# Decoder layer on one core: the attention stage's loop over batches written out

### What does this kernel compute?

```python
def reference(x, ctx_1024, ...):
    x = _layernorm(x + _L0_attn_ref(x, Wqkv, bqkv, Wo, bo))      # 16 heads of 32, causal, ALiBi distances
    x = _layernorm(x + _L0_xattn_ref(x, ctx_1024, Wq, bq, Wk, bk))
    x = _layernorm(x + _L0_ffn_ref(x, Wg, ..., bsd))             # 2 rounds of 6 of 8 experts and 2 shared
    return x

# _L0_attn_ref
scores = jnp.einsum('bhid,bhjd->bhij', q, k) * scale + alibi_causal_bias(s, NUM_HEADS)
out = jnp.einsum('bhij,bhjd->bhid', jax.nn.softmax(scores, axis=-1), v)
return out.transpose(0, 2, 1, 3).reshape(b, s, 512) @ Wo + bo

# _L0_xattn_ref
query = jnp.einsum('bnc,dc->bnd', ctx, Wq) + bq
key = jnp.einsum('bnc,dc->bnd', ctx, Wk) + bk
return jnp.einsum('bln,bmn->blm', x, jax.nn.softmax(jnp.einsum('bnd,bmd->bnm', query, key), axis=-1))
```

### Which lines change?

On each of the five engines (GpSimd is `pool`, SyncE is `sp`) the loop over batches 0 to 2 in the attention stage becomes a loop of Python, which writes the body out three times with the batch as a number. The instructions and their order within a batch stay; what a wait compares with and the addresses in DRAM become constants. The loop of the feed-forward stage stays.

```diff
@@ sync @@
-            with sp.Fori(0, B - 1) as i:
+            for i in range(B - 1):
                 entry(i, False)
             entry(B - 1, True)
@@ gpsimd @@
-            with pool.Fori(0, B - 1) as i:
+            for i in range(B - 1):
                 entry(i, False)
             entry(B - 1, True)
@@ scalar @@
-            with act.Fori(0, B - 1) as i:
+            for i in range(B - 1):
                 entry(i, False)
             entry(B - 1, True)
@@ tensor @@
-            with pe.Fori(0, B - 1) as i:
+            for i in range(B - 1):
                 entry(i, False)
             entry(B - 1, True)
@@ vector @@
-            with dve.Fori(0, B - 1) as i:
+            for i in range(B - 1):
                 entry(i, False)
             entry(B - 1, True)
```

### What did one profiled run look like?

One profiled execution on the slowest core, in us unless ns is written; L12 is line 12 of the kernel. 1 busy time (PEld: TensorE's weight loads), 2 busy tenths in 40 slices (PEclk: granted clock), 3 DMA queues, 4 the chain that ended last, 5 costly groups with the idle time before them and its releaser, 6 DMA issues.

```text
span 1534.8 us, 21156 instructions
## 1 busy us (share of the span) xinstructions
PE 1423.7 (93%) x6904; PEld 1140.1 (74%) x6904; DVE 900.1 (59%) x1993; ACT 511.4 (33%) x1142; POOL 225.5 (15%) x242
## 2 busy tenths in 40 slices
PE   7889989888988668999999999999999999999996
PEld 5668767776876557878887887887887887887885
DVE  5766576476577578845555545556454556544555
ACT  2772684285286121222112113122122212112221
POOL 2222123022222069800000000000000000000000
PEclk9999999999999879999999999999999999999998
DMA  7704722750670033200020000011000002000001
GB/s 259 190 19 124 234 69 74 215 137 28 185 213 1 28 96 94 82 0 1 1 85 27 1 1 1 1 69 44 1 0 1 1 1 98 28 0 1 1 0 42
DMA packets 41311, 94.02 MB, mean 61 GB/s; under 512 B 4945, under 2 KB 10833, under 8 KB 38769
## 3 DMA queue, kind: packets, MB, share of 16 engines
q1 hardware_dynamic: 41200, 92.68, 20.1%
HBM read 61.21 MB, written 31.46 MB: 60 GB/s over the span
## 4 chain that ended last, share of the span: by engine, by line
PE 57%; DVE 5%; issue 2%; ACT 1%; DMA 0%; POOL 0%; SPq 0%; DVEq 0%; ACTq 0%; POOLq 0%
PE acc L1326 22%; PE ring L1248 21%; PE ring L1308 11%; PE ring L1347 1%; PE ring L1290 1%; DVE h_hi L1441 1%; PE acc L1375 0%; DVE stats L1513 0%; DVE h_lo L1442 0%; DVE stage L1511 0%; ACT h L1227 0%; DVE g_lo L1463 0%; DVE h L1456 0%; DVE g_hi L1462 0%; PE acc L1336 0%
## 5 line engine op out<-in xcount | busy, mean ns | idle before, releaser
L1235 ACT ACTIVATE ring<-ring,b_sw 128x512 f32<-128x512 f32 x128 | 84.2, 663 | 384.7 <-PE ring L1308 384.6
L1248 PE MATMUL ring<-x_parts_hi,w_up_hi 128*128 128x512 f32 x512 | 201.5, 393 | 0.4 <-issue 0.4
L1248 PE MATMUL ring<-x_parts_hi,w_up_lo 128*128 128x512 f32 x512 | 199.9, 390 | 0.0
L1248 PE MATMUL ring<-x_parts_lo,w_up_hi 128*128 128x512 f32 x512 | 199.7, 390 | 0.0
L1227 ACT ACTIVATE h<-ring,b_up 128x512 f32<-128x512 f32 x128 | 88.2, 690 | 257.2 <-PE ring L1248 229.4
L476 ACT ACTIVATE a_probs<-a_probs,a_ntop 128x512 f32<-128x512 f32 (+3 forms) x256 | 141.1, 555 | 32.2 <-DVE a_ntop L813 22.8
L1450 DVE TENSOR_TENSOR h<-h,ring 128x512 f32<-128x512 f32 x96 | 61.7, 684 | 148.9 <-PE ring L1290 148.9
L809 DVE CUSTOM_DVE_ANT_0 a_probs<-a_s,a_dist 128x512 f32<-128x512 f32 (+3 forms) x256 | 110.3, 487 | 59.3 <-PE a_s L663 51.7
L1441 DVE CAST h_hi<-h 128x512 fp32r<-128x512 f32 x128 | 61.0, 477 | 132.1 <-ACT h L1227 126.4
L1203 POOL TENSOR_SCALAR rstd<-mv 128x1 f32<-128x1 f32 x16 | 4.2, 264 | 867.8 <-DVE mv L1515 867.8
L1456 DVE TENSOR_TENSOR h<-h,ring 128x512 f32<-128x512 f32 x128 | 87.5, 683 | 73.5 <-ACT ring L1235 73.5
(11 more groups left out here) (236 smaller groups left out, 2821.8 us busy)
## 6 DMA issues: line engine op xcount, KB each, us to landing
qk_parts<-a_nat SPq DMA_DIRECT2D x32, 512.0 KB, 3.2
a_stack_q<-qk_parts SPq DMA_DIRECT2D x48, 256.0 KB, 5.0
a_stack_k<-qk_parts SPq DMA_DIRECT2D x48, 256.0 KB, 6.4
a_probs_t<-in_xt SPq DMA_DIRECT2D x4, 1024.0 KB, 4.8
a_x<-in_x SPq DMA_DIRECT2D x4, 1024.0 KB, 8.4
x_rows<-a_x SPq DMA_DIRECT2D x16, 256.0 KB, 6.1
stage<-x_rows SPq DMA_DIRECT2D x14, 256.0 KB, 2.8
out_rows<-stage SPq DMA_DIRECT2D x14, 256.0 KB, 2.0
```

What stands on the lines that cost most here:

```text
L1235: act.activation(z[:], z[:], ACT.Silu, bias=b_sw[:, sw_of(u), m:m + 1]).then_inc(s_silu, 1)
L1248: mm = pe.matmul(out, lhs, rhs, start=(n == 0), stop=(n == len(pairs) - 1))
```

### How long did it take before?

| | |
|---|---|
| median of 3 runs | 1536.47 us (1535.61 to 1540.4) |
| the profiled execution | 1536.59 us, its span 1534.8 us |
| instructions in the profile | 21156 |
| TensorE (PE) busy | 1423.7 us, 93% |
| VectorE (DVE) busy | 900.1 us, 59% |
| ScalarE (ACT) busy | 511.4 us, 33% |
| GpSimd (POOL) busy | 225.5 us, 15% |

### What did the forecast say?

TensorE, busy 93% of the span, was taken as the bound. Removing both jumps back was to gain 7.5 to 12.3 us, taken as 9: 1536.5 - 9 = 1527.5, rounded to 1528 us, range 1522 to 1534 us.

### Faster or slower?

The kernel needs nearly the same time, 0.46% less.

The changed kernel took 1529.84 us, median of 6 runs (1526.03 to 1535.16), against 1536.47 us before (1535.61 to 1540.4 in the same comparison): ratio 0.9954, 95% interval 0.9933 to 0.9975. In a second comparison it was 1529.33 against 1537.34 us, ratio 0.9942 (0.9929 to 0.9955). So the gain is 6.6 to 8.0 us.

The account below looks back on a forecast made before the run.

Parts of the forecast that it names:

- The jump back is what differs: Heads of batches 1 and 2: ScalarE idle 3.48 and 5.92 us before its first exponential, 1.76 us in the written-out batch.
- TensorE restarts on a lower clock: Heads of a looped batch: after standing 5.23 us for ScalarE's copy of a projection, TensorE restarts on a lower clock.
- Constants give nothing inside a batch: Inside a batch: matmuls per head otherwise keep their pace, so nothing expected from waits and addresses as constants.
- Nothing in the feed-forward stage: Feed-forward stage: no gain expected there.
- The size: between 7.5 and 12.3 us, taken as 9: Batches 1 and 2: gain from removing both jumps back, 7.5 to 12.3 us by the batch compared with, taken as 9.
- The upper bound: Batches 1 and 2 each come to the last batch's 58.1 us: gain 4.2 + 8.1 = 12.3 us.
- The lower bound of 7.5 us: Batches 1 and 2 only come to batch 0's 60.5 us: gain 1.8 + 5.7 = 7.5 us.
- The strongest other side: Batches 0 to 2: fetching three times the code, ten stops of 1.3 us give about 1541 us; slower by over 0.3%: 0.05.

### Why was the prediction right?

**The main cause.** In the kernel before, at each of the two jumps back to the loop's head, ScalarE and VectorE stood still, and TensorE ran dry behind them: the branch and the first instruction behind it lie 3.9 and 6.4 us apart on ScalarE, 3.3 and about 3 us on VectorE. The reading, argued below, is that the instructions there had to be fetched. In the profiled execution TensorE's wait for the first copied projection was 2.79 us in batch 1 and 5.23 us in batch 2 against 1.07 us each in the written-out kernel: 1.7 + 4.2 = 5.9 us. After the longer wait TensorE also restarted on a lower clock (one matmul per 0.43 us for 0.23; the granted clock is 0.50 from 299.0 to 304.4 us). Timeline of TensorE in the kernel before, the projection of 12 matmuls behind that wait and the scores after it:

```profile
301.38 0.63 PE L588 MATMUL a_proj<-a_xt_lo,a_w_qkv_hi 128*128 128x512 f32 x1
...
303.94 0.63 PE L588 MATMUL a_proj<-a_xt_lo,a_w_qkv_hi 128*128 128x512 f32 x1
304.37 0.43 PE L588 MATMUL a_proj<-a_xt_hi,a_w_qkv_lo 128*128 128x512 f32 x1
...
305.33 0.81 PE L663 MATMUL a_s<-a_stack_k,a_stack_q 96*128 96x512 f32 x4
```

From its first matmul at 300.79 to the scores at 305.33 us it took 4.5 us, written out (a second profiled run) 2.85 us:

```profile
289.92 0.50 PE L588 MATMUL a_proj<-a_xt_hi,a_w_qkv_hi 128*128 128x512 f32 x1 [1.06 <-ACT a_raw L453]
...
292.77 0.80 PE L663 MATMUL a_s<-a_stack_k,a_stack_q 96*128 96x512 f32 x4
```

That is 1.7 us more. Together 7.6 us, and the kernel gained 6.6 us in one comparison and 8.0 us in the other.

That it is neither the jump itself nor the registers is shown by a kernel with all five loops kept and one instruction more at the top of each pass, BRANCH_PREFETCH_HINT in the profile: same registers, same jumps, yet ScalarE's first instruction came 0.2 us after each branch, and TensorE's waits at the starts were 1.06 us in both batches. Batch 2 of it:

```profile
289.83 0.50 PE L588 MATMUL a_proj<-a_xt_hi,a_w_qkv_hi 128*128 128x512 f32 x1 [1.06 <-ACT a_raw L453]
```

That it is the fetch is inferred, from the DMA record above all: behind both jumps of the kernel before, ScalarE goes on 1.7 us after an instruction packet of 8 KB starts (at 167.7 and 296.1 us, its first exponentials at 169.40 and 297.78 us). And where the waits are gone the packets are too: from 2 us before to 7 us after the first scores 1 in each batch with the hint, for 5 and 4.

**Step by step.** The loss by the 10th head, used below, is how much later VectorE ends its part of a batch's 10th head, counted from the batch's first score matmul, than in an undisturbed written-out batch at a granted clock of 1.00.

- *The jump back is what differs between the looped batches and the written-out one, and ScalarE stands idle behind it.* Right, but in batch 1 it was mostly VectorE, which the forecast's working left out there. VectorE's first mask came 1.92 us after the scores (0.59 us written out), and only 0.4 us of the loss was ScalarE's. With the loop kept on VectorE alone and the other engines written out the kernel took 1537.10 us and TensorE waited 2.40 and 2.25 us; with it kept on ScalarE alone 1541.62 us and 5.04 and 5.09 us. TensorE itself lost nothing at its own jump; the first scores of batch 2 start at 291.07 us, 0.23 us after the last projection matmul.
- *TensorE restarts on a lower clock.* It did in batch 2 of the kernel before (granted clock 0.50 from 299.0 to 304.4 us) and not in batch 1 (1.00 from 172 to 176 us). The length of the wait alone does not say when: behind 2.40 us (loop on VectorE alone) it did as well, behind 2.79 us it did not.
- *Constants give nothing inside a batch.* Right as far as the traces go: 57.9 us for the heads of a looped batch at a clock of 1.00, 58.1 us for a written-out one. The kernels' times don't show this by themselves: the kernel with hinted loops took 1532.94 and, in a second comparison, 1536.13 us; in their profiled executions VectorE stood still for 4.71 and 4.36 us in the written-out batch behind the loop.
- *Nothing in the feed-forward stage.* Right within what one execution differs from another: from the end of VectorE's part of the last batch's 16th head to the end of the span it took 1053.8 us before, 1054.2 and 1050.7 us in two profiled executions of the changed kernel.
- *The size: between 7.5 and 12.3 us, taken as 9.* The place of the loss was right and the size too large by 1 to 2.4 us. The mis-sized term was what batches 1 and 2 lose over a whole set of heads. The upper bound took all 4.2 and 8.1 us as things of the jump, and the 9 us, a choice between the bounds, part of it. By the 10th head only 1.8 and 5.8 us were lost; the other 2.4 and 2.2 us came behind it, with a lower granted clock (0.88 and 0.89 from the 10th to the 16th head), and the written-out kernel pays such losses as well: 5.2, 0.7, 5.1 and 2.2 us by the 16th head of its four batches in the first profiled run, 0.1 to 0.7 us in a second. The lower bound of 7.5 us, which took the first batch, entered without a jump, as the yardstick, allowed for this. It would have been the better forecast.
- *The strongest other side: stops of 1 to 2 us while the straight code is fetched.* It did not happen. By the 10th head the written-out kernel has lost at most 0.1 us in any batch, and it fetches 1.38 MB for 1.34, not three times as much.

**How the parts add up.** The loss by the 10th head, summed over the four batches, against how much slower than the written-out kernel (about 1529.6 us) each one ran: kernel before 7.8 and 7.6 us; loop on ScalarE alone 12.3 and 12.0; all loops, with the stores at a batch's end held back into the next batch, 5.5 and 4.8; hinted loops 3.8 and 3.3, again 6.0 and 6.5; loop on VectorE alone 5.7 and 7.5. Only the last is off by more than 1 us. The sums are of one profiled execution each, the times are medians, so part of the agreement may be luck: whether the clock falls in the first heads need not be the same in every execution.

**What stays open**: what decides when the clock falls, behind a wait and behind the 10th head; whether VectorE's rest of about 1 us at a jump with few transfers is fixed; why the instruction packet ahead of ScalarE came 2.6 us after the first scores in one batch, at a DMA share of 103.5%, and 4.9 to 5.0 us after them in the other three, at shares of 101 to 103%; what stopped VectorE behind the hinted loops (an instruction packet 2.3 and 2.0 us before it went on points at a fetch).

### What carries over to other kernels?

Look at the first instructions behind a hardware loop's jump back, on each engine, beside a pass that is written out: idle time there that ends on "issue", or an input that was ready long before, may be code that is not there yet. Here I read it so, as ScalarE's 3.9 and 6.4 us behind the jump became 0.2 us with a BRANCH_PREFETCH_HINT at the top of each pass. Look at which engine has it: a loop kept on ScalarE alone made the kernel 12.0 us slower than the written-out one, on VectorE alone 7.5 us. And look at what the DMA queues hold at the jump: in batch 2 ScalarE was 3.1 us late with the stores of the old batch under way and under 0.1 us with them held back. And when the yardstick is a whole stretch, split off first what even batches without a jump lose to the clock: here 4.6 of the 12.3 us were of that kind.

### What did the runs show of the hardware?

- At the jump into batch 2 what ScalarE lost depended on the data that was moving. With 1.83 MB in 5 us (a DMA share of 102.5%) no instruction packet came through and ScalarE started 3.1 us after its input; with a batch's two last stores issued 6.4 and 6.0 us later it started under 0.1 us after it. But one batch earlier an instruction packet did come through in 3 us at a share of 103.5%, and ScalarE was only 0.4 us late.
- ScalarE went on 1.6 to 1.7 us after an 8 KB instruction packet started, behind both jumps of the kernel before and both of the kernel with the loop on ScalarE alone; VectorE's first mask came 2.5 and 2.2 us after one in the kernel before.
- Writing out the loop on four of five engines, all but ScalarE, made the kernel slower than on none, 1541.62 against 1537.51 us: TensorE's wait behind the one jump that was left was long in both batches (5.04 and 5.09 us, for 2.79 and 5.23 us).
- With all loops kept and a BRANCH_PREFETCH_HINT at the top of each pass the starts cost nothing (TensorE waited 1.06 us, for 1.06 to 1.07 written out; ScalarE's first instruction came 0.2 us after the branch), but both runs had a stop of 4.71 and 4.36 us on VectorE at the same instruction of the written-out batch behind the loop.
- After an idle time of 5.23 us TensorE ran its first eight 128x512 matmuls at about one per 0.43 us before it came back to one per 0.23 us; after 2.79 us it started at 0.23 us. After shorter waits the lower pace was there too: after 2.40 us (loop on VectorE alone) six came at 0.43 us, and after 1.96 us (all loops, stores held back) eight.
